# Longer and fewer count bursts, a fourth count bank, and the last 113 classes in the first layer's bank

**Trace summary.** The page is one execution under the profiler, slowest core; times in us unless marked ns, Lnnn a source line. Parts: engine busy times, 40 slices in busy tenths (PEclk is TensorE's granted clock), DMA queues, the critical chain, the costliest instruction groups (busy, mean ns, idle before and its releaser), DMA issues.

```text
span 139.5 us, 3423 instructions
## 1 busy us (share of the span) xinstructions
PE 133.7 (96%) x1508; PEld 107.9 (77%) x1508; DVE 110.0 (79%) x100; ACT 67.0 (48%) x147; POOL 27.8 (20%) x23
## 2 busy tenths in 40 slices
PE   5999899999999999999999999999999999999991
PEld 5989778877867886878768886788687876888870
DVE  2999999999996999699978999699969995010032
ACT  4499698961418413760548141841476054710210
POOL 2699969994000000000000000000000000000000
PEclk9999999999999999999999999999999999999999
DMA  3999993000002000200002000200020000200004
GB/s 79 363 310 294 349 366 144 0 5 0 0 0 96 2 0 5 92 7 0 0 0 96 0 0 5 92 5 0 0 92 5 0 0 8 88 0 5 0 4 180
DMA packets 7386, 9.39 MB, mean 67 GB/s; under 512 B 644, under 2 KB 6120, under 8 KB 7372
## 3 DMA queue, kind: packets, MB, share of 16 engines
q1 hardware_dynamic: 7228, 9.04, 19.9%
q10 hardware_dynamic: 144, 0.13, 0.3%
HBM read 6.61 MB, written 2.56 MB: 66 GB/s over the span
## 4 chain that ended last, share of the span: by engine, by line
PE 87%; DVE 7%; DMA 2%; ACT 1%; issue 1%
PE acc L414 47%; PE counts L397 17%; PE fin L446 11%; PE acc L430 6%; DVE hot L240 6%; DMA ids_i<-ids 2%; PE acc L441 1%; PE fin L403 1%; PE acc L425 1%; PE counts L451 1%; ACT bits L324 1%; DVE y L297 1%; DVE lows L147 0%; DVE ids_i L221 0%; DVE lows_i L219 0%
## 5 line engine op out<-in xcount | busy, mean ns | idle before, releaser
L240 DVE TENSOR_TENSOR hot<-lows,digit_bank 100x4096 bf16<-100x4096 bf16 (+3 forms) x26 | 72.1, 2774 | 6.5 <-ACT highs L303 6.5
L414 PE MATMUL acc<-w_parts,bits 128*128 128x512 f32 x280 | 70.4, 399 | 0.0
L324 ACT ACTIVATE bits<-counts 128x440 fp32r<-128x440 f32 (+1 forms) x96 | 44.7, 547 | 51.0 <-PE counts L397 51.0
L414 PEld LDWEIGHTS acc<-w_parts,bits 128*128 128x128 f32 x280 | 50.2, 188 | 9.9 <-issue 0.2
L397 PEld LDWEIGHTS counts<-hot 100*128 100x128 bf16 x1024 | 28.8, 96 | 6.5 <-issue 5.6
L397 PE MATMUL counts<-hot 100*128 100x40 bf16 x1024 | 31.3, 180 | 0.1
L240 DVE TENSOR_TENSOR hot<-highs,digit_bank 100x1280 bf16<-100x1280 bf16 (+3 forms) x26 | 25.2, 968 | 0.0
L187 POOL TENSOR_TENSOR w_parts<-w_place,w_parts 128x1024 fp32r<-128x1024 f32 x10 | 23.5, 2399 | 1.3 <-ACT w_parts L316 1.3
L446 PE MATMUL fin<-w_s,hT 128*128 128x512 f32 (+1 forms) x56 | 16.4, 432 | 0.0
L252 DVE TENSOR_TENSOR h<-acc,h_high 128x256 f32<-128x256 f32 x8 | 3.4, 420 | 14.2 <-ACT h_high L333 14.2
L446 PEld LDWEIGHTS fin<-w_s,hT 128*128 128x128 f32 x56 | 9.3, 190 | 6.4 <-issue 5.8
(11 more groups left out here) (33 smaller groups left out, 26.0 us busy)
## 6 DMA issues: line engine op xcount, KB each, us to landing
w_place<-w SPq DMA_DIRECT2D x10, 512.0 KB, 9.8
out<-y SPq DMA_DIRECT2D x7, 312.5 KB, 2.5
w_s<-w SPq DMA_DIRECT2D x1, 625.0 KB, 7.9
b_s<-b SPq DMA_DIRECT2D x1, 312.5 KB, 7.6
ids_i<-ids SPq DMA_DIRECT2D x1, 300.0 KB
out<-y ACTq DMA_DIRECT2D x1, 128.0 KB, 2.1
out<-y SPq DMA_DIRECT2D x1, 128.0 KB, 2.1
ids_i<-ids SPq DMA_DIRECT2D x1, 100.0 KB
```

What stands on the lines that cost most here:

```text
L240: last = nc.vector.tensor_tensor(hot[:, lo:hi, at:at + width].rearrange("m b (v w) -> m b v w", w=2), digits[:, rows, :].unsqueeze(2).broa ...
L324: nc.scalar.activation(bits[:, t % 2, :, lo:hi], counts[:, step % COUNT_SLOTS, 0:(hi - lo) * HI].rearrange("p (b k) -> p k b", k=HI), ACT. ...
L414: last = nc.tensor.matmul(acc[:, half * BANK:(half + 1) * BANK], bits[:, half, k, :], w_parts[:, k].rearrange("p x d -> p (x d)"), start=( ...
```

**Timings so far.**

| | before |
|---|---|
| time, median of 3 runs | 141.52 us (141.37 to 141.93) |
| the profiled execution: time, span | 141.3 us, 139.5 us |
| TensorE busy | 133.7 us, 96% of the span |
| TensorE weight loads | 107.9 us, 77% |
| VectorE busy | 110.0 us, 79% |
| ScalarE busy | 67.0 us, 48% |
| chain that ended last | TensorE 87%, VectorE 7%, DMA 2%, ScalarE 1% |
| granted TensorE clock | 9 tenths or more in every slice |

**Task.**

```python
B, M, N, D, C = (1024, 100, 5000, 256, 625)
bipr = jnp.zeros((b, n + 1), jnp.float32)
bipr = bipr.at[jnp.arange(b)[:, None], x].set(1.0)
bipr = bipr[:, :-1]
h = bipr @ W1.T + b1
return h @ W2.T + b2
```

**Patch.** For tiles 2 to 7 the 128 rows are counted in bursts of 48, 48 and 32 rows, in steps of up to 12 rows, instead of four bursts of 32 in steps of 11, 11 and 10; tiles 0 and 1 keep their bursts. The blocks of one-hots of these tiles become 48, 48 and 32 rows. The three bursts come after 14, 25 and 35 matmuls of the next tile's first layer. The counts rotate over four banks of PSUM instead of three. The bank for that comes from `fin`, which shrinks to one: the products of classes 512 to 624 go to the half of the first layer's bank that is free by then, so the first layer of two tiles later waits for VectorE's addition of the second bias, and that addition is made in two instructions (512 and 113 columns). For the last tile but one the transposition comes after 20 matmuls of the first layer instead of 27.

```diff
-COUNT_SLOTS = 3
-STEPS = [(burst + lo, burst + hi) for burst in range(0, TILE, 32) for lo, hi in ((0, 11), (11, 22), (22, 32))]
-COUNT_STEPS = len(STEPS)
-BURSTS = COUNT_STEPS // COUNT_SLOTS
+
+COUNT_SLOTS = 4
+EARLY_BURSTS = [[(burst + lo, burst + hi) for lo, hi in ((0, 11), (11, 22), (22, 32))] for burst in range(0, TILE, 32)]
+BURSTS = [[(lo, min(lo + 12, TILE)) for lo in range(burst, min(burst + 48, TILE), 12)] for burst in range(0, TILE, 48)]
 FIRST_BLOCKS = [(0, 32), (32, 64), (64, 96), (96, 118), (118, 128)]
-BLOCKS = [(0, 64), (64, 96), (96, 128)]
+SECOND_BLOCKS = [(0, 64), (64, 96), (96, 128)]
+BLOCKS = [(0, 48), (48, 96), (96, 128)]
...
 WHOLE_CHUNKS = [9]
-HI_BEFORE = [20, 27, 31, 35]
+HI_BEFORE = [14, 25, 35]
 WARM_UP = 14
 KEEP_WARM = 8
-assert len(HI_BEFORE) == BURSTS and TILES % 2 == 0
-assert CHUNK_HI * CHUNKS == HI and 11 * HI <= BANK
+assert len(HI_BEFORE) == len(BURSTS) and TILES % 2 == 0
+assert CHUNK_HI * CHUNKS == HI and 12 * HI <= BANK
 def blocks_of(t):
-    return FIRST_BLOCKS if t == 0 else BLOCKS
+    return (FIRST_BLOCKS, SECOND_BLOCKS)[t] if t < 2 else BLOCKS
+
+
+def bursts_of(t):
+    return EARLY_BURSTS if t < 2 else BURSTS
+
+
+def steps_of(t):
+    return [step for burst in bursts_of(t) for step in burst]
+
+
+def steps_until(t, row=TILE - 1):
+
+    earlier = sum(len(steps_of(u)) for u in range(t))
+    return earlier + 1 + [lo <= row < hi for lo, hi in steps_of(t)].index(True)
 def blocks_until(t, row):
...
         wrap_psum = digit_bank[0:IDS, TILE:2 * TILE]
         id_psum = digit_bank[0:IDS, 2 * TILE:3 * TILE].bitcast(i32)
         acc = ctx.enter_context(nc.psum_tensor("acc", [TILE, 2 * BANK], f32))
-        fin = ctx.enter_context(nc.psum_tensor("fin", [P, 2 * BANK], f32))
+        fin = ctx.enter_context(nc.psum_tensor("fin", [P, BANK], f32))
+
+        def products_psum(t, part):
+
+            lo, hi = BANKS_OF_CLASSES[part]
+            return fin[:, lo:hi] if part == 0 else acc[:, t % 2 * BANK + D:t % 2 * BANK + D + hi - lo]
         hT_psum = [acc[:, half * BANK:half * BANK + D].rearrange("p (c b) -> p c b", c=D_HALVES)
                    for half in range(2)]
...
                     if n == 0:
                         dve.wait_ge(digits_ready, t)
-                    dve.wait_ge(counted, (t - 1) * COUNT_STEPS + hi // 32 * COUNT_SLOTS)
+                    dve.wait_ge(counted, steps_until(t - 1, hi - 1))
                 rows = slice(t * TILE + lo, t * TILE + hi)
                 for digits, at, width in ((lows, 0, LO), (highs, LO, HI)):
                     if t == 0 and n == 0 and digits is highs:
...
                 dve.wait_ge(fin_ready, t + 1)
                 if t >= 2:
                     dve.wait_ge(y_stored[t % 2], (t // 2) * 16)
-                nc.vector.tensor_tensor(y[:, t % 2, :], fin[:, 0:CLASSES], b2_s[:, :], ALU.add)\
-                    .then_inc(y_ready, 1)
+                for part, (lo, hi) in enumerate(BANKS_OF_CLASSES):
+                    last = nc.vector.tensor_tensor(y[:, t % 2, lo:hi], products_psum(t, part), b2_s[:, lo:hi], ALU.add)
+                last.then_inc(y_ready, 1)
             dve.wait_ge(const_made, 1)
             nc.vector.tensor_copy(digit_bank[:, 0:LO // 2].bitcast(i32), digit[:, :].bitcast(i32))\
...
                 nc.scalar.activation(w_parts[:, chunk(c), 0, :], w1_s[:, chunk(c), :], ACT.Copy)\
                     .then_inc(w_high_ready, 1)
-            def to_bits(t, step):
-                lo, hi = STEPS[step]
-                act.wait_ge(counted, t * COUNT_STEPS + step + 1)
-                if step == 0 and t >= 2:
+            def to_bits(t, lo, hi):
+                act.wait_ge(counted, steps_until(t, lo))
+                if lo == 0 and t >= 2:
                     act.wait_ge(acc_ready, t - 1)
                 nc.scalar.activation(
                     bits[:, t % 2, :, lo:hi],
-                    counts[:, step % COUNT_SLOTS, 0:(hi - lo) * HI].rearrange("p (b k) -> p k b", k=HI),
+                    counts[:, (steps_until(t, lo) - 1) % COUNT_SLOTS, 0:(hi - lo) * HI].rearrange("p (b k) -> p k b", k=HI),
                     ACT.Sign).then_inc(bits_ready, 1)
             def take_high(t):
...
                 last.then_inc(hT_ready, 1)
             def burst_to_bits(t, burst):
-                for step in range(burst * COUNT_SLOTS, (burst + 1) * COUNT_SLOTS):
-                    to_bits(t, step)
+                for lo, hi in bursts_of(t)[burst]:
+                    to_bits(t, lo, hi)
             act.wait_ge(ids_landed[0], 16)
             nc.scalar.activation(g_x[:, :], ids_i[:, rows_of(1)], ACT.Copy).then_inc(g_widened, 1)
...
             act.wait_ge(small_landed, 3 * 16)
             for t in range(TILES):
                 take_high(t)
-                for burst in range(BURSTS):
+                for burst in range(len(BURSTS)):
                     if t + 2 < TILES:
                         burst_to_bits(t + 2, burst)
                     if burst == 0:
...
         def _(pe):
             def count(t, burst):
                 made = 0
-                for step in range(burst * COUNT_SLOTS, (burst + 1) * COUNT_SLOTS):
-                    if blocks_until(t, STEPS[step][1] - 1) > made:
-                        made = blocks_until(t, STEPS[step][1] - 1)
+                for lo, hi in bursts_of(t)[burst]:
+                    if blocks_until(t, hi - 1) > made:
+                        made = blocks_until(t, hi - 1)
                         pe.wait_ge(hot_ready, made)
-                    if t * COUNT_STEPS + step >= COUNT_SLOTS:
-
-                        pe.wait_ge(bits_ready, t * COUNT_STEPS + step - COUNT_SLOTS + 1)
-                    lo, hi = STEPS[step]
+                    step = steps_until(t, lo) - 1
+                    if step >= COUNT_SLOTS:
+
+                        pe.wait_ge(bits_ready, step - COUNT_SLOTS + 1)
                     for r in range(lo, hi):
                         last = nc.tensor.matmul(counts[:, step % COUNT_SLOTS, (r - lo) * HI:(r - lo + 1) * HI],
                                                 hot[:, r, 0:LO], hot[:, r, LO:LO + HI], start=True, stop=True)
...
             def first_layer(t, lo, hi):
                 half = t % 2
                 if lo == 0:
-                    pe.wait_ge(bits_ready, (t + 1) * COUNT_STEPS)
+                    pe.wait_ge(bits_ready, steps_until(t))
                     if t >= 2:
                         pe.wait_ge(h_ready, t - 1)
+
+                        pe.wait_ge(y_ready, t - 1)
                 for k in range(lo, hi):
                     if t == 1 and k % CHUNK_HI == 0:
                         pe.wait_ge(w_low_ready, k // CHUNK_HI + 1)
...
             def products(t, part, c):
                 lo, hi = BANKS_OF_CLASSES[part]
-                return nc.tensor.matmul(fin[:, lo:hi], hT[:, t % 2, c, :], w2_s[:, c, lo:hi],
+                return nc.tensor.matmul(products_psum(t, part), hT[:, t % 2, c, :], w2_s[:, c, lo:hi],
                                         start=(c == 0), stop=(c == D_HALVES - 1))
             def last_products(n, c):
...
             pe.wait_ge(const_made, 3)
             keep_warm(WARM_UP)
-            for burst in range(BURSTS):
+            for burst in range(len(EARLY_BURSTS)):
                 count(0, burst)
-                if burst < BURSTS - 1:
+                if burst < len(EARLY_BURSTS) - 1:
                     keep_warm(KEEP_WARM)
-            pe.wait_ge(bits_ready, COUNT_STEPS)
+            pe.wait_ge(bits_ready, steps_until(0))
             for c in range(5):
                 first_tile(c)
             count(1, 0)
...
                 first_layer(t + 1, done, HI)
             t = TILES - 2
-            first_layer(t + 1, 0, HI_BEFORE[1])
+            first_layer(t + 1, 0, HI // 2)
             transpose_h(t)
-            first_layer(t + 1, HI_BEFORE[1], HI)
+            first_layer(t + 1, HI // 2, HI)
             pe.wait_ge(hT_ready, TILES - 1)
             pe.wait_ge(y_ready, TILES - 2)
```

**Outcome.** Change in run time: -0.22%.

The changed kernel takes 141.07 us in the median (140.69 to 141.29, 17 runs), the kernel before 141.37 us in the same comparison (141.07 to 141.93, 17 runs). The ratio is 0.9978, with a 95% interval of 0.9969 to 0.9987: faster by 0.30 us, between 0.18 and 0.44 us. The profiled execution of the changed kernel took 141.21 us.

A forecast was written before the change was run, and what follows sets the result against it. The prediction took TensorE's matmuls to bound tiles 2 to 7. One switch less in each of six tiles, 6 x (0.10 + 0.01) = 0.67 us, gave 141.52 - 0.67 = 140.85 us, range 140.4 to 141.4.

The forecast's parts named there:

- the limit from start to end of each tile: Tiles 2 to 7: the chain of waits runs through TensorE's matmuls alone, so TensorE sets the time.
- The feeders: VectorE's one-hots after the second burst: start at 3.25 us, take 4.4, there at 7.65, wanted at 8.8; no wait.
- the way to a slower kernel: First burst of five tiles: later widening and longer addition make TensorE wait 0.3 us, giving 142.35 us; slower 0.07.
- The banks: Count banks in PSUM: the fourth bank and the shared bank remove no wait that the chain shows.
- 0.10 us of first layer: First layer on TensorE: each piece ahead of a burst carries 0.10 us beside its matmuls, saved once per tile.
- 0.01 us of counts: Bursts of counts on TensorE: a fixed part of about 0.01 us per burst, beside 0.025 a row.

**Why the time came out lower, and by about half of what was forecast.**

**The main cause.** The kernel is faster, 141.07 us against 141.37, because each of tiles 2 to 7 has one burst of counts less, and with it one piece less of first-layer matmuls on TensorE, which sets the time. (A piece is a run of these matmuls that nothing else interrupts.) With four bursts of 32 rows put back, and everything else of the change kept, the kernel took 141.38 us against 141.35 for the kernel before, and a tile in the steady part 15.122 us against 15.123; the changed kernel has 15.055.

**What bounds the kernel.** The prediction took TensorE as the limit from start to end of each tile. That held: in the steady part the chain that ended last stays on TensorE, and from the second row on each row of a burst starts 24 to 27 ns after the one before it, so burst and piece follow each other without a wait.

**The feeders.** The prediction estimated that VectorE's next one-hots would start 3.25 us after the second burst's start, be there at 7.65 and be wanted at 8.8. The trace has 3.09, 7.51 and 8.87 us, so the way to a slower kernel, a wait for these one-hots, did not come about.

**The banks.** The prediction said that the fourth bank and the shared bank remove no wait that the chain shows. For the kernel before, with its short bursts, that is so. With long ones they prevent one: with three banks the changed kernel took 143.55 us, each of the 12 long bursts waiting 0.22 us for ScalarE.

**The size: the term that was mis-sized.** The prediction took 0.10 us of first layer and 0.01 us of counts for each burst removed, and 0.67 us for six tiles. Measured are 0.068 us a tile: 0.014 in the counts, as estimated, and 0.054 in the first layer instead of 0.10. The traced tiles give 6 x 0.068 = 0.41 us, the times 0.30 us (0.18 to 0.44). That the forecast of 140.85 us lies only 0.22 us from the measured 141.07 is in part luck: it started from 141.52 us, the median of three runs of the kernel before, which took 141.37 over 17 runs; from there the same sum gives 140.70.

The 0.10 was read from a piece of 4 matmuls, as a price paid once ahead of each burst, and so every other piece was held to stay at the price it had. (The price of a piece is what it takes over 0.2267 us for each of its matmuls, the spacing that long pieces settle to.) That is the step that failed. Dropping one piece of 4 saved 0.103 us, but the three pieces that remain cost 0.049 us more than they did, 0.032 of it where a piece of 10 stands in place of one of 4. The sum of a tile's prices went from 0.436 (25, 7, 4 and 4 matmuls) to 0.382 (19, 11 and 10), which is 0.054 less. With the same three bursts but pieces of 28, 8 and 4 matmuls the sum is 0.360 us, a tile takes 15.033 us, and that kernel took 140.81 us.

The intervals from start to start of the matmuls show what a price is made of (the last interval leads to the burst):

```text
before,  4 matmuls, ns:  313 233 231 230
before,  4 matmuls, ns:  312 230 233 239
before, 25 matmuls, ns:  313 232 231 227 227 226 227 227 226 227 ... 230
before, 25 matmuls, ns:  312 230 233 236 228 231 232 231 227 227 ... 230
after,  10 matmuls, ns:  313 229 233 236 224 231 236 228 233 239
after,  19 matmuls, ns:  312 230 233 236 226 232 231 227 226 227 ... 230
```

Each piece behind a burst pays first about 313 - 227 = 86 ns. I read this as a weight load that the burst ahead of it can't hide, which is argued and not shown. For it speaks that the piece's second load starts 83 to 85 ns after the first matmul, where later loads start 2 to 4 ns after the matmul ahead. Against it speaks that in each piece of 19 or 25 one later load starts 85 to 104 ns after the matmul ahead, and its matmul is on time.

After the first interval there are two ways to go on. Some pieces are down to 227 ns from the fourth interval on, and 4 or 25 matmuls then cost the same 0.10 us. Others stay between 224 and 236 ns for longer, and then the price depends on where the piece ends: 0.107 us for 4, which end before they have paid it all, 0.135 for 10, which pay it nearly to the end, 0.116 for 19 and 0.123 for 25, which settle after seven or eight intervals. In the kernel before, the pieces of 4 and 25 went the first way in three of the five steady tiles, and in the same three tiles of the run with four bursts put back. In the changed kernel all pieces of 10 and 19 go the second way. So the length of a piece is only a part of its price. What decides between the two ways is open: the traces show them, and no run here tells the cause.

The Trainium skill, TensorE: Matmul & The Clock Gate, section "LDWEIGHTS (loading the stationary operand)", puts a weight load at its columns / 1.2 ns, which as an estimate from that page is 107 ns for 128 columns. The trace agrees in the 108 to 110 ns from the first load of a piece to its second; the row of one such load reads 188 ns, and where the two differ the measurement decides. The Trainium skill, TensorE: Matmul & The Clock Gate, section "Back-to-back issue gap", speaks of an issue floor of about 25 ns for up to 64 columns; the trace agrees, with mostly 25 to 26 ns from one count of 40 columns to the next, in the middle of a burst of 32 as of 48 rows. So a longer burst has no cheaper rows, only fewer ends.

**What to carry to other kernels.**

Where TensorE is the limit and two kinds of matmul alternate, count the switches and read the price of one from the starts of the matmuls, in more than one tile and not from a short piece alone: here it runs from 0.10 us (4 matmuls) to 0.135 us (10), and pieces of 25 in the same kernel cost 0.10 or 0.123 us. To merge two pieces does not save the price of one, if the merged piece then pays more; look at the positions of the switches as well as at their number. A longer burst needs as many buffers as the consumer is behind: the fourth bank was worth nothing with bursts of 32 rows and 2.5 us with bursts of 48.

**What was not expected of the hardware.**

The spacing of equal matmuls inside one piece is not even from the second interval on: 224 to 236 ns, in some pieces for two intervals and in others for up to nine, then 226 to 227 ns. The granted clock was 1.00 from 31.6 to 120 us in both traces, the 2.4 GHz level, so the clock does not explain it. The Trainium skill, TensorE: Matmul & The Clock Gate, section "Back-to-back issue gap", gives about 131 ns as a sustained spacing at 512 columns, and N / 2.4 + 2.5 for an isolated matmul, which for 512 columns is 216 ns as an estimate; here the settled spacing of 512 columns in this kernel's 32-bit type is 227 ns, above both, and the measurement decides.
